# Graph attention passes: softmax sums from TensorE's products, rows and one-hot columns handed over by single groups

### What is the reference?

```python
def gat_conv(x, src, dst, edge_attr, W, att_src, att_dst, W_edge, att_edge, bias):
    ...
    h = (x @ W).reshape(n, HEADS, C)
    a_src = (h * att_src).sum(-1)
    a_dst = (h * att_dst).sum(-1)
    e = (ea @ W_edge).reshape(-1, HEADS, C)
    a_edge = (e * att_edge).sum(-1)
    alpha = jax.nn.leaky_relu(a_src[src] + a_dst[dst] + a_edge, 0.2)
    m = jax.lax.stop_gradient(jax.ops.segment_max(alpha, dst, n))
    alpha = jnp.exp(alpha - m[dst])
    s = jax.ops.segment_sum(alpha, dst, n)
    alpha = alpha / (s[dst] + 1e-16)
    out = jax.ops.segment_sum(alpha[:, :, None] * h[src], dst, n)
    return out.reshape(n, H) + bias
```

### What does the change do?

The softmax sums of a node are no longer made by scans, stored and gathered. Behind each product TensorE multiplies the same one-hot columns by the four columns of weights of the item (`pT`), into four columns per bucket in the last PSUM bank (`weight_sums`), from where VectorE reads them after the pass. The scans of the sums, their store (`run4_d`), their 25 gathers per layer and one of three small transposes are gone. In the pass `heads` waits for TensorE at every group, `weigh` stands one group behind it instead of two, and ScalarE, before it loads a group, waits for the store of one slot of tiles instead of all four. The whole diff:

```diff
@@ -63,7 +63,7 @@
 FRONT = 32
 RW = D + HEADS
 ZMAX_AT = (316, 292)
-SEG_AFTER, PROB_AFTER, SSEG_AFTER = 8, 60, 60
+SEG_AFTER, PROB_AFTER = 8, 60
 BIG = 1e30
 FAR = float(1 << 20)
 LN_EPS = 1e-5
@@ -173,6 +173,7 @@
         quad_word = gat[0:1, 4 * BUCKETS + ITEMS_RUN // GROUP:4 * BUCKETS + 2 * (ITEMS_RUN // GROUP)].bitcast(I32)
         first_tiles = rings[0:1, 2 * IPAD - ITEMS_RUN:2 * IPAD].bitcast(I32)
         acc1 = ps[:, P:NP + P]
+        weight_sums = ps[:, 7 * 512 + 4:7 * 512 + 4 + 4 * BUCKETS]
         flag = sb("flag", [1, 1], I32)
         item_f, thresh = rows[:, 0:8 * IBLK], rows[:, P:P + BUCKETS]
         item_i = sb("item_i", [P, 2 * IBLK], I32)
@@ -191,7 +192,7 @@
         z_d = dram("z_d", [EP, 4])
         seg_d = dram("seg_d", [EP, 8])
         run8_d = dram("run8_d", [EP, 8])
-        run4_d = [dram(f"run4_{i}", [EP, 4]) for i in range(4)]
+        run4_d = [dram(f"run4_{i}", [EP, 4]) for i in range(2)]
         p_d = [dram(f"p_{i}", [EP, 4]) for i in range(2)]
         tw_d = dram("tw_d", [3, EW])
         ea16_d = dram("ea16_d", [30, EW], BF16)
@@ -679,7 +680,7 @@
                     pool.wait_ge(S("run8_out"), 16)
                     node_gather(aeloop8, run8_d, "aeloop_rows", 8)
                 pool.wait_ge(S("runmax_out"), 16 * (g + 1))
-                node_gather(zmax, run4_d[2 * g], "zmax_rows", 4)
+                node_gather(zmax, run4_d[g], "zmax_rows", 4)
                 gather_tiles(g, at, at + SEG_AFTER)
                 at += SEG_AFTER
 
@@ -696,10 +697,6 @@
                 for c in range(IBLK):
                     gather(prob_rows[:, c * 512:(c + 1) * 512], p_d[g].rearrange("(t e) h -> t (e h)", e=P),
                            item_i[:, IBLK + c:IBLK + c + 1], "prob_rows")
-                gather_tiles(g, at, at + SSEG_AFTER)
-                at += SSEG_AFTER
-                pool.wait_ge(S("runsum_out"), 16 * (g + 1))
-                node_gather(sseg, run4_d[2 * g + 1], "sseg_rows", 4)
                 gather_tiles(g, at, TQUADS * GROUP)
 
 
@@ -778,25 +775,30 @@
             def weighted_pass(m):
 
                 clear()
+                pe.matmul(ps[:, 7 * 512:7 * 512 + P], zeros[:], zeros[:], start=True, stop=False,
+                          skip_group_check=True)
                 with pe.Fori(0, TURNS) as i:
                     for g in range(QUADS):
                         one_bucket = pe.value_load(quad_row[0:1, bass.ds(i * QUADS + g, 1)], min_val=0, max_val=BUCKETS)
 
                         def product(place, u):
-                            return pe.matmul(ps[:, bass.ds(place, P)], hot[:, u * P:(u + 1) * P],
-                                             rows[:, u * P:(u + 1) * P], start=False, stop=False, skip_group_check=True)
+                            pe.matmul(ps[:, bass.ds(place * P, P)], hot[:, u * P:(u + 1) * P],
+                                      rows[:, u * P:(u + 1) * P], start=False, stop=False, skip_group_check=True)
+                            return pe.matmul(ps[:, bass.ds(place * 4 + 7 * 512, 4)], hot[:, u * P:(u + 1) * P],
+                                             pT[:, bass.ds(i * (RING * 4) + u * 4, 4)], start=False, stop=False,
+                                             skip_group_check=True)
 
 
                         with pe.If(one_bucket > 0):
                             pe.wait_ge(S("item_ready"), i * QUADS + (m * TURNS * QUADS + g + 1))
                             for u in range(g * GROUP, (g + 1) * GROUP):
-                                last = product(one_bucket * P, u)
+                                last = product(one_bucket, u)
                             last.then_inc(S("item_done"), GROUP)
                         with pe.Else():
                             pe.wait_ge(S("item_ready"), i * QUADS + (m * TURNS * QUADS + g + 1))
                             for u in range(g * GROUP, (g + 1) * GROUP):
                                 b = pe.value_load(bk_row[0:1, bass.ds(i * RING + u, 1)], min_val=0, max_val=BUCKETS - 1)
-                                product(b * P + P, u).then_inc(S("item_done"), 1)
+                                product(b + 1, u).then_inc(S("item_done"), 1)
 
             def count_edges():
 
@@ -1117,9 +1119,8 @@
                 find_sources(g)
                 if g == 0:
                     small_turn(1, 8)
-                small_turn(2 + 3 * g, 4)
-                small_turn(3 + 3 * g, 8)
-                small_turn(4 + 3 * g, 4)
+                small_turn(2 + 2 * g, 4)
+                small_turn(3 + 2 * g, 8)
                 pe.wait_ge(S("prob_rows"), 16 * IBLK * (g + 1))
                 pe.wait_ge(S("table_rows"), 2 + g)
                 item_turn(prob_rows, "columns_ps")
@@ -1323,7 +1324,7 @@
                     act.wait_ge(S("run8"), 2)
                     act.dma_start(run8_d.rearrange("(p j) h -> p (j h)", p=P), fillw).then_inc(S("run8_out"), 16)
                 act.wait_ge(S("runmax"), g + 1)
-                act.dma_start(run4_d[2 * g].rearrange("(p j) h -> p (j h)", p=P), run).then_inc(S("runmax_out"), 16)
+                act.dma_start(run4_d[g].rearrange("(p j) h -> p (j h)", p=P), run).then_inc(S("runmax_out"), 16)
                 act.wait_ge(S("am"), 2 * g + 2)
                 nc.scalar.activation(ploop, ploop, ACT.Exp).then_inc(S("ploop"), 1)
                 act.wait_ge(S("seg_out"), 16 * BUCKETS * (g + 1))
@@ -1333,13 +1334,10 @@
                 nc.scalar.activation(z, z, ACT.Exp).then_inc(S("prob"), 1)
                 act.wait_ge(S("prob"), g + 1)
                 act.dma_start(p_d[g].rearrange("(p j) h -> p (j h)", p=P), z).then_inc(S("p_out"), 16)
-                act.wait_ge(S("runsum"), g + 1)
-                act.dma_start(run4_d[2 * g + 1].rearrange("(p j) h -> p (j h)", p=P), run).then_inc(S("runsum_out"), 16)
 
                 def load_rows(i, q, tiles_done):
 
-                    for slot in range(4):
-                        hold(act, S(f"tile_out{slot}"), tiles_done(slot))
+                    hold(act, S(f"tile_out{q}"), tiles_done)
                     k = i * QUADS + q
                     one_bucket = act.value_load(quad_row[0:1, bass.ds(k, 1)], min_val=0, max_val=BUCKETS)
                     with act.If(one_bucket > 0):
@@ -1359,10 +1357,10 @@
 
                 with act.Fori(0, TQUADS // 4) as i:
                     for q in range(QUADS):
-                        load_rows(i, q, lambda slot: i * 16 + tiles_out(g, slot, 1 if slot <= q else 0))
+                        load_rows(i, q, i * 16 + tiles_out(g, q, 1))
                 for i in range(TQUADS // 4, TURNS):
                     for q in range(QUADS):
-                        load_rows(i, q, lambda slot: tiles_out(g, slot, (min(i * QUADS + q, TQUADS - 1) - slot) // 4 + 1))
+                        load_rows(i, q, tiles_out(g, q, (min(i * QUADS + q, TQUADS - 1) - q) // 4 + 1))
                 norm([(G[0], G[2])], 6 + g)
                 act.wait_ge(S("elu_min"), g + 1)
                 nc.scalar.activation(G[2], G[2], ACT.Exp).then_inc(S("elu_exp"), 1)
@@ -1591,9 +1589,8 @@
 
             def weighted_pass(n, m):
                 def heads(i, k, g):
-                    if g % 2 == 0:
-
-                        hold(dve, S("item_done"), i * RING + (m * ITEMS_RUN + g * GROUP + HALF))
+
+                    hold(dve, S("item_done"), i * RING + (m * ITEMS_RUN + g * GROUP + GROUP))
                     group_heads(k, g)
 
                 def weigh(i, k, g):
@@ -1603,14 +1600,13 @@
                     vec.tensor_tensor(cut(group, C), cut(group, C), wide(pT[:, bass.ds(k * (4 * GROUP), 4 * GROUP)], C),
                                       ALU.mult).then_inc(S("item_ready"), 1)
 
-                parts = [(heads, 0), (weigh, 2)]
+                parts = [(heads, 0), (weigh, 1)]
                 for g in range(QUADS):
                     group_step(0, g, parts, first=True)
                 with dve.Fori(1, TURNS) as i:
                     for g in range(QUADS):
                         group_step(i, g, parts)
-                for g in range(2):
-                    group_step(TURNS, g, parts[1:])
+                group_step(TURNS, 0, parts[1:])
                 passed(m)
 
             def norm(xs, n, ready=None):
@@ -1940,19 +1936,11 @@
                 link(vec.tensor_tensor(z_v, z_v, fill_v[:, :, 4:8], ALU.subtract))
 
                 vec.tensor_scalar(z, z, 0.0, None, ALU.min).then_inc(S("alpha"), 1)
-                dve.wait_ge(S("prob"), g + 1)
-                dve.wait_ge(S("runmax_out"), 16 * (g + 1))
-                for h in range(4):
-                    last = vec.tensor_tensor_scan(run_v[:, :, h], keep[:], z_v[:, :, h], 0.0, ALU.mult, ALU.add)
-                link(last)
-                across(run_v, 4, False, ALU.mult, ALU.add, 0.0).then_inc(S("runsum"), 1)
                 dve.wait_ge(S("columns_ps"), g + 2)
                 item_columns(pT, g + 2)
                 weighted_pass(1 + g, g)
-                dve.wait_ge(S("sseg_rows"), 16 * BUCKETS * (g + 1))
```

(3 more changed lines are left out.)

### What does the profiler show before the change?

How to read it: one execution, slowest core, us unless ns; L and a number is a source line. 1 busy time by engine, 2 the same in 40 slices (tenths; PEclk the granted TensorE clock), 3 DMA queues, 4 the chain that set the end, 5 groups by cost and what they waited for, 6 DMA issues and landing times.

```text
span 5445.1 us, 95296 instructions
## 1 busy us (share of the span) xinstructions
PE 3550.3 (65%) x22609; PEld 2710.4 (50%) x22610; DVE 3039.5 (56%) x7006; ACT 965.7 (18%) x1878; POOL 2852.1 (52%) x2908
## 2 busy tenths in 40 slices
PE   0666799998899999999765500466656540266655
PEld 0555445554666776767555500355555540255544
DVE  4999502021677777777359943344446972444434
ACT  0344300010344444444112100000002210000001
POOL 2000132000677777776027777777743777777770
PEclk9899899998899999999776655566666665565656
DMA  2200011001222222222025542566652553556661
GB/s 56 26 0 0 18 53 44 1 1 38 76 68 68 69 71 69 69 69 63 28 43 106 105 154 79 165 177 189 196 140 61 106 118 97 154 162 194 194 181 52
DMA packets 562065, 484.59 MB, mean 89 GB/s; under 512 B 192481, under 2 KB 468841, under 8 KB 559260
## 3 DMA queue, kind: packets, MB, share of 16 engines
q0 software_dynamic: 86864, 172.48, 13.2%
q1 hardware_dynamic: 395884, 172.96, 11.9%
q10 hardware_dynamic: 79200, 137.73, 8.1%
HBM read 337.28 MB, written 145.62 MB: 89 GB/s over the span
## 4 chain that ended last, share of the span: by engine, by line
POOL 30%; PE 26%; issue 18%; DVE 13%; DVEq 4%; DMA 3%; ACT 2%; SPq 1%; POOLq 0%; ACTq 0%; PEldq 0%
POOL mem L592 27%; PE ps L826 9%; PE ps L816 3%; POOL gat L592 2%; PE ps L712 2%; DVE mem L1715 2%; DVEq L1748 2%; DVE rings L1588 2%; PE ps L1008 1%; PE ps L990 1%; DVE rings L1516 1%; PE ps L741 1%; PE ps L735 1%; DMA mem<-tab,srcI 1%; PE ps L747 1%
## 5 line engine op out<-in xcount | busy, mean ns | idle before, releaser
L592 POOL DMA_INDIRECT mem<-tab,srcI x1616 | 1651.2, 1022 | 856.5 <-issue 485.5
L786 PE MATMUL ps<-rings 128*128 128x128 f32 x3328 | 769.0, 403 | 451.8 <-DVE rings L1603 385.0
L592 POOL DMA_INDIRECT rings<-tab,srcI x832 | 861.7, 1036 | 381.2 <-issue 238.6
L786 PEld LDWEIGHTS ps<-rings 128*128 128x128 f32 x3328 | 661.3, 295 | 559.5 <-issue 559.3
L1588 DVE TENSOR_TENSOR rings<-iota,dloc 128x512 f32<-128x512 f32 x624 | 428.2, 687 | 652.7 <-PE ps L786 636.2
L826 PE MATMUL ps<-mem 128*128 128x512 fp8e4 (+1 forms) x2450 | 485.5, 361 | 24.3 <-ACT mem L1203 15.4
L816 PE MATMUL ps<-rings,mem 128*128 128x128 bf16 x4160 | 317.8, 237 | 157.6 <-DVE rings L1516 121.5
L990 PE MATMUL ps<-mem,rings 128*128 128x256 f32 x1664 | 417.5, 396 | 0.7 <-DVE mem L1730 0.7
L990 PEld LDWEIGHTS ps<-mem,rings 128*128 128x128 f32 x1664 | 336.4, 202 | 150.3 <-issue 111.2
L816 PEld LDWEIGHTS ps<-rings,mem 128*128 128x128 bf16 x4160 | 270.1, 107 | 205.3 <-DVE rings L1516 187.0
L826 PEld LDWEIGHTS ps<-mem 128*128 128x128 bf16 x2450 | 227.5, 99 | 277.8 <-issue 21.8
(11 more groups left out here) (309 smaller groups left out, 5198.1 us busy)
## 6 DMA issues: line engine op xcount, KB each, us to landing
rows_d<-mem SPq DMA_DIRECT2D x404, 256.0 KB
rings<-rows_d ACTq DMA_DIRECT2D x376, 256.0 KB
mem<-tab,srcI POOLq DMA_INDIRECT x1616
mem<-ea_d SPq DMA_DIRECT2D x188, 90.0 KB
rings<-tab,srcI POOLq DMA_INDIRECT x832
rings<-rows_d ACTq DMA_DIRECT2D x160, 64.0 KB
run<-mem ACTq DMA_DIRECT2D x4, 1612.0 KB, 6.6
mem<-seg_d ACTq DMA_DIRECT2D x2, 3224.0 KB, 11.4
```

The costliest lines, as they stand in the source:

```text
L592: pool.indirect_dma_start(dst, None, table, bass.IndirectOffsetOnAxis(index, 0)).then_inc(S(sem), 16)
L786: return pe.matmul(ps[:, bass.ds(place, P)], hot[:, u * P:(u + 1) * P], rows[:, u * P:(u + 1) * P], start=False, stop=False, skip_group_ch ...
```

### What were the times without the change?

| what | value |
|---|---|
| time, median of 3 runs | 5450.8 us |
| the profiled execution's own time | 5446.93 us |
| its span | 5445.1 us |
| mean granted TensorE clock | 0.769 |
| busy: PE, PEld, DVE, ACT, POOL | 65%, 50%, 56%, 18%, 52% |
| weighted pass of the first attention layer | 3463 to 4059 us |
| weighted pass of the second | 4726 to 5352 us |

### Did it help?

Run time went up by 3.8%.

The kernel after takes 5650.7 us (median of 4 runs, 5646.1 to 5657.7) against 5450.0 us before: a ratio of 1.0375, 95% interval 1.0355 to 1.0395, 200.7 us slower. The profiled execution took 5657.69 us, its span is 5655.8 us, and its mean granted TensorE clock is 0.735 (0.769 before).

The account below looks back on a forecast made before the run. The prediction took GpSimd's chain of source-row gathers as the bound: 5450.8 less 65 for removed gathers and 10 for shorter drains gives 5376, with a few us allowed for longer TensorE groups 5380 us; range 5350 to 5500 in 8 of 10 cases.

Parts of the forecast that it names:

- The gathers of source rows set the end before: In both attention layers the waits run through GpSimd's source-row gathers, the last at 5325.4 us; the weighted pass only keeps up.
- Taking 25 gathers a layer out of GpSimd's queue gives 65 us: In each layer's GpSimd queue, 25 gathers of sums at 1.30 us go: 32.5 us a layer, 65 us for two.
- The shorter drain of the finer hand-overs gives 10 us: After the last gather, one group of lag and single hand-overs should save some 5 us a layer, 10 in the sum.
- TensorE and VectorE wait for each other in every pair of groups, and the finer hand-over removes that: In the weighted pass, TensorE waits for VectorE, idle 1.70 us before, in every pair of groups; finer hand-over removes this.
- A group with the second products takes about 2.4 us, so TensorE still fits under the gathers' 2.7: In the pass, eight loads and narrow products add 1.2 us to a four-tile group: about 2.4 us, within layer one's 2.7.
- The base of 1.15 us a group: TensorE's time for a group of four tiles before the change, taken from the timeline as 1.15 us.
- The price of 0.151 us for a one-column load and matmul: TensorE's cost per narrow product: fifty one-column products took 7.55 us, 0.151 us each, so eight add 1.2 us a group.
- The clock should rise when TensorE is busier: In the passes, granted clock 0.65 and 0.62 was put down to TensorE idling a third of the time; busier should raise it.
- The strongest way to slower: In the passes, clock stays, address computations and mixed groups bring 3.1 us a group: 645 us a pass, 5515 total; slower 0.20.
- Its 13 us for layer two: In the slower case, layer two was to end about 13 us later, beside 50 us for layer one.

### Why was the prediction wrong?

The main cause of the 200 us is the second, four-column product behind each tile's product. It doubles TensorE's loads and matmuls, to 16 for a group of four tiles, and with it the granted clock fell from 0.65 to 0.50 and stayed there through both passes, where each load with its matmul takes 0.213 us: 3.4 us a group, where the pass before had 2.9 (595 us for 208 groups). With the narrow products left out, all else kept, the kernel took 5389 us; with them, 5651 us. The number of products is not enough for the loss: with the second product made 128 columns wide instead of four, the clock was 0.84 and the kernel took 5397.5 us.

Point by point:

- **The gathers of source rows set the end before: right.** Without the narrow products the kernel took 5389 us, 1.1% less than before, and its passes ended 22 us after the last gather was issued (26 before).
- **Taking 25 gathers a layer out of GpSimd's queue gives 65 us: right in size, but in the kernel after never seen at the end.** The finer hand-overs alone, on the kernel before, took 5463.9 us; with the scans, the store and the gathers of the sums gone as well, it was 5389.1 us, 75 us less. In the kernel after the last gather of the first layer was issued at 4013.2 us instead of 4031.9, but TensorE worked until 4180.6.
- **The shorter drain of the finer hand-overs gives 10 us: wrong, the kernel lost time by them.** They made the kernel before 16 us slower (5463.9 us against 5447.6). The drain, the time from the last gather to the last product, did get shorter, by about 4 us a layer, but the gathers were issued more slowly: 145 and 148 in 200 us instead of 153. With the 75 us above, the net gain without narrow products is 58 us, where 75 were forecast.
- **TensorE and VectorE wait for each other in every pair of groups, and the finer hand-over removes that: right.** VectorE's waits for TensorE ahead of the one-hot columns fell from 652 us to 50 with the finer hand-overs alone.
- **A group with the second products takes about 2.4 us, so TensorE still fits under the gathers' 2.7: the step that failed.** It took 3.4 us, and a pass 721 us, 3.47 us for each of 208 groups. Two readings went into it. The base of 1.15 us a group was taken from a stretch at the upper clock level (granted clock 1.00), while the same trace shows two groups in 3.53 us mostly at the lower one. The price of 0.151 us for a one-column load and matmul came from a stretch of mixed clock (0.71), with 25 products run as 50 matmuls; at the lower level it is 0.213 us, as much as for 128 columns.
- **The clock should rise when TensorE is busier: the step that decided the sign, and it failed too.** TensorE went from 127 busy us in 200 to 198, and the clock from 0.65 to 0.50. With the second product made 128 columns wide, and the same number of loads and matmuls, the clock was 0.84 to 0.87 and the kernel took 5397.5 us. With that one size put back to four columns the clock was 0.50 again and the time 5634 us, in one run. With the four-column products kept and the old, coarser hand-overs put back, which left TensorE idle a fifth of the time, it was 0.50 as well, and the time 6077 us in one run. With the finer hand-overs alone and no second product, the clock rose from 0.62 to 0.73 at the same busy time, 127 us in 200.
- **The strongest way to slower**, that the clock does not rise and a group takes 3.1 us, 5515 us in all, pointed at the right engine and the clock but not at the fall to 0.50. With the measured 3.47 us a pass is 721 us, not 645, and layer one ended 122 us later, not 50. Its 13 us for layer two do not follow from 645 us against 626, which are 19; there the end moved by another 89 us, a pass 95 us longer that began 6 us sooner. Slower was given one chance in five.

The Trainium skill, in "TensorE: Matmul & The Clock Gate", Part 1, has the array at 1.2 GHz by default and at 2.4 GHz when busy: "activity releases the throttle". The two levels are what these traces show. The busy time of the profile did not tell them apart here: a TensorE busy for 198 of 200 us stayed at 1.2 GHz for both passes of the kernel after, and in the kernel without the second products one busy for 122 of 200 us had a mean granted clock of 0.74. Why the four-column products go with the lower level, no run here shows.

### What carries over to other kernels?

A product of a few columns behind a full load of weights is not nearly free: in f32 it cost here as much as one of 128 columns, and beside it the granted clock of the whole pass stayed at the lower level. Before adding work to an engine with idle time, price its present work at the lower clock level, from a stretch of the trace that ran there, and only then ask whether it fits. And a finer hand-over is worth what the engine that it feeds is worth: where TensorE set the end it saved 427 us (one run), and where the gathers set it the kernel became 0.3% slower, with the gathers themselves issued more slowly.

### What did the runs show of the hardware?

More work ran faster: widening the second product of each tile from 4 to 128 columns took the kernel from 5634 to 5397.5 us, while the granted clock in the first pass went from 0.50 to 0.84 and 0.87, and a load with its matmul from 0.213 to 0.11 us at the upper level. At the lower level the step from one load and matmul to the next was the same for the f32 products of 4 and of 128 columns; at the upper level these passes show it for 128 columns alone. TensorE's busy share did not tell the clock: it was 0.50 at 99% busy and at 78%, 0.74 at 61%, and 0.84 at 83%.
